# Flamingo gated attention and fp4 feed-forward: the layer-norm statistics of the attention part move from VectorE to ScalarE, three tiles ahead

## What was changed

VectorE's `bn_stats` and `bn_aggr` are gone from the steps. For tiles 2 and up ScalarE copies x to `xn` with a running sum, GpSimd makes the negated mean, ScalarE squares the centred rows with a running sum, and GpSimd makes variance, `rstd` and `shift` in four small operations. Step t now prepares tile t + 3 where it prepared t + 2. The loads of SyncE are as they were. `keep` and `hide` share memory with `E`, and two constants are set earlier.

```diff
@@ GpSimd
+            def row_mean(t, a):
+                pool.wait_ge(x_summed, t - 1)
+                nc.gpsimd.tensor_tensor(neg_mean[:, a, :], x_sum[:, a, :], K["minus_share"][:], ALU.mult).then_inc(negated, 1)
+
+            def row_rstd(t, a):
+                pool.wait_ge(squares_summed, t - 1)
+                nc.gpsimd.tensor_tensor(var[:, a, :], square_sum[:, a, :], K["share"][:], ALU.mult).then_inc(var_done, 1)
+                pool.wait_ge(var_done, t - 1)
+                nc.gpsimd.tensor_tensor(var_eps[:, a, :], var[:, a, :], K["eps"][:], ALU.add).then_inc(eps_added, 1)
+                pool.wait_ge(eps_added, t + 1)
+                wait_past(pool, xn_done, t - 1)
+                nc.gpsimd.tensor_tensor(rstd[:, a, :], var_eps[:, a, :], K["neg_half"][:], ALU.pow).then_inc(rstd_done, 1)
+                pool.wait_ge(rstd_done, t + 1)
+                nc.gpsimd.tensor_tensor(shift[:, a, :], neg_mean[:, a, :], rstd[:, a, :], ALU.mult).then_inc(shift_done, 1)
...
             def step(t, a, j):
-                if not isinstance(t, int) or t + 2 <= TILES:
-                    ln_rstd(t + 2, a)
+                norm = not isinstance(t, int) or t + 3 <= TILES
                 weight_divide(t + 1, 1 - a)
+                if norm:
+                    row_mean(t + 3, 1 - a)
                 pool.wait_ge(w_abs_done, t + 2)
+                if norm and not is_tile(t, 0):
+                    row_rstd(t + 3, 1 - a)
                 if past(t, 2):
                     residual(t - 2)
                 weight_round(t + 1, 1 - a)
...
@@ ScalarE
+            def row_sum(t, a, j):
+                if is_tile(t, TILES):
+                    act.wait_ge(x1_done, 1)
+                else:
+                    act.wait_ge(x_in[a], 16 * (j + 1))
+                act.wait_ge(xT_lo, t - 1)
+                nc.scalar.activation(xn[:, a, :], tile(t), ACT.Copy, accum_out=x_sum[:, a, :]).then_inc(x_summed, 1)
+
+            def row_square(t, a):
+                act.wait_ge(negated, t + 1)
+                nc.scalar.activation(squares[:], xn[:, a, :], ACT.Square, bias=neg_mean[:, a, :],
+                                     accum_out=square_sum[:, a, :]).then_inc(squares_summed, 1)
...
             def step(t, a, j):
...
+                if is_tile(t, 0):
+                    first_step(t, a)
+                else:
+                    norm = not isinstance(t, int) or t + 3 <= TILES
                     weight_high(t, slot(a, W_JOB))
+                    if norm:
+                        row_sum(t + 3, 1 - a, j + 1 + a)
+                    weight_abs(t + 1)
                     exp(t, 0)
-                    weight_abs(t + 1)
-                    if not isinstance(t, int) or t + 2 <= TILES:
-                        ln_apply(t + 2, a)
+                    if norm:
+                        row_square(t + 3, 1 - a)
                     q_high(t + 1, 1 - a, slot(a, Q_JOB))
                     o_high(t - 1, slot(a, OT_JOB))
...
+                    if ahead(t, 2):
+                        x_high(t + 2, slot(a, X_JOB))
+                    p_high(t, 0)
+                    if norm:
+                        row_apply(t + 3, 1 - a)
+                    exp(t, 1)
                     gate(t - 1, slot(a, WO_JOB))
+                    p_high(t, 1)
...
@@ VectorE
             def step(t, a, j):
                 first = is_tile(t, 0)
-                stat = not isinstance(t, int) or t + 2 <= TILES
-                if stat:
-                    ln_stats(t + 2, a, j + 1)
                 weight_amax(t + 1, 1 - a, j + a)
-                if stat:
-                    dve.wait_ge(stats_done, t + 3)
                 weight_scale(t + 1)
-                if stat:
-                    ln_moments(t + 2, a)
                 weight_inverse(t + 1, 1 - a)
```

More of the change, by code:

```diff
@@ L124, in build @@
             gates=sb("gates", [P, 2]), eps=sb("eps", [P, 1]), neg_half=sb("neg_half", [P, 1]),
+            share=sb("share", [P, 1]), minus_share=sb("minus_share", [P, 1]),
         )
@@ L150, in attention @@
         Vh, Vl = (sb(n, [P, BATCH, 2, BLKS * SLOTS, VW], F16) for n in ("Vh", "Vl"))
-        keep, hide = sb("keep", [P, BATCH, KEYS]), sb("hide", [P, BATCH, KEYS])
         kept, kept_inv, none = (sb(n, [P, BATCH]) for n in ("kept", "kept_inv", "none"))
@@ L158, in attention @@
             ("stats", 6), ("moments", 2), ("var_eps", 1), ("neg_mean", 1), ("rstd", 1), ("shift", 1)))
-        xn = sb("xn", [P, 2, D])
+        x_sum, square_sum, var = (sb(n, [P, 2, 1]) for n in ("x_sum", "square_sum", "var"))
+        xn, squares = sb("xn", [P, 2, D]), sb("x_squares", [P, D], BF16)
         xTh, xTl = sb("xTh", [P, KC * P], F16), sb("xTl", [P, KC * P], F16)
@@ L164, in attention @@
         E = sb("E", [P, 2, PADDED])
+        keep, hide = (E[:, i, 0:BATCH * KEYS].rearrange("p (b k) -> p b k", b=BATCH) for i in range(2))
         PTh, PTl = sb("PTh", [P, 2, PADDED], F16), sb("PTl", [P, 2, PADDED], F16)
@@ L223, in attention @@
             sem(n) for n in ("stats_done", "moments_done", "eps_added", "negated", "rstd_done", "shift_done", "xn_done"))
+        x_summed, squares_summed, var_done = sem("x_summed"), sem("squares_summed"), sem("var_done")
         xT_ps, xT_hi, xT_lo = sem("xT_ps"), sem("xT_hi"), sem("xT_lo")
@@ L296, in _ @@
             nc.gpsimd.memset(K["neg_half"][:], -0.5).then_inc(eps_set, 1)
+            nc.gpsimd.memset(K["share"][:], 1.0 / D).then_inc(eps_set, 1)
+            nc.gpsimd.memset(K["minus_share"][:], -1.0 / D).then_inc(eps_set, 1)
             nc.gpsimd.memset(Kh[:], 0.0).then_inc(zeroed, 1)
@@ L334, in residual @@
                 nc.gpsimd.tensor_tensor(tile(t), gated[:], tile(t), ALU.add).then_inc(x1_done, 1)
-            pool.wait_ge(eps_set, 2)
+            pool.wait_ge(eps_set, 4)
             ln_rstd(0, 0)
@@ L344, in _ @@
             weight_divide(0, 0)
+            row_mean(2, 0)
             pool.wait_ge(w_abs_done, 1)
             weight_round(0, 0)
+            row_rstd(2, 0)
             def step(t, a, j):
-                if not isinstance(t, int) or t + 2 <= TILES:
-                    ln_rstd(t + 2, a)
+                norm = not isinstance(t, int) or t + 3 <= TILES
                 weight_divide(t + 1, 1 - a)
+                if norm:
+                    row_mean(t + 3, 1 - a)
                 pool.wait_ge(w_abs_done, t + 2)
+                if norm and not is_tile(t, 0):
+                    row_rstd(t + 3, 1 - a)
                 if past(t, 2):
@@ L355, in step @@
                 weight_round(t + 1, 1 - a)
-            over_tiles(pool, step)
+                if is_tile(t, 0):
+                    row_rstd(3, 1)
+            over_tiles(pool, step, tail=2)
             residual(TILES - 2)
@@ L399, in values_high, with row_apply @@
                 nc.scalar.activation(Vh[:, i // 2, i % 2, :, DH], live[:, i // 2, :], ACT.Copy).then_inc(vals_hi, 1)
+            def row_sum(t, a, j):
[9 more added lines that the diff above has]
+                                     accum_out=square_sum[:, a, :]).then_inc(squares_summed, 1)
+            def row_apply(t, a):
+                act.wait_ge(shift_done, t + 1)
+                if is_tile(t, TILES):
+                    act.wait_ge(w_x_done, Z_JOB - 1)
+                nc.scalar.activation(w_raw[:, Z_JOB % 2, :] if is_tile(t, TILES) else xn[:, a, :], xn[:, a, :], ACT.Identity,
+                                     bias=shift[:, a, :], scale=rstd[:, a, :]).then_inc(xn_done, 1)
             def ln_apply(t, a):
                 act.wait_ge(shift_done, t + 1)
[L403 to L406, removed]
+                nc.scalar.activation(xn[:, a, :], tile(t), ACT.Identity,
                                      bias=shift[:, a, :], scale=rstd[:, a, :]).then_inc(xn_done, 1)
@@ L463, in _, with first_step @@
             nc.scalar.activation(gates_tanh[:], gates_in[:], ACT.Tanh).then_inc(tanhed, 1)
+            row_sum(2, 0, 1)
+            def first_step(t, a):
+                q_high(1, 1, slot(a, Q_JOB))
+                row_square(2, 0)
+                exp(0, 0)
+                row_apply(2, 0)
+                weight_abs(1)
+                values_high(0)
+                values_high(1)
+                split_high("o")
+                values_high(2)
+                values_high(3)
+                x_high(2, slot(0, X_JOB))
+                p_high(0, 0)
+                row_sum(3, 1, 1)
+                row_square(3, 1)
+                exp(0, 1)
+                act.wait_ge(gates_done, 1)
+                p_high(0, 1)
+                weight_high(0, slot(a, W_JOB))
+                row_apply(3, 1)
@@ L465, in step @@
             def step(t, a, j):
-                first = is_tile(t, 0)
-                if not first:
+                if is_tile(t, 0):
+                    first_step(t, a)
+                else:
+                    norm = not isinstance(t, int) or t + 3 <= TILES
                     weight_high(t, slot(a, W_JOB))
+                    if norm:
```

(30 more changed lines are left out.)

## The program it belongs to

```python
def _layernorm(x, axis=-1, eps=1e-05):
    m = jnp.mean(x, axis=axis, keepdims=True)
    v = jnp.var(x, axis=axis, keepdims=True)
    return (x - m) / jnp.sqrt(v + eps)

# x: (2, 2048, 512); ctx_1024: (2, 77, 512); 16 heads of 32; key mask (2, 77)
def _L0_xattn_ref(H, T, mask, Wq, Wk, Wv, Wo):
    q = shape(H @ Wq, Lq) * dph ** (-0.5)
    k, v = shape(T @ Wk, Lkv), shape(T @ Wv, Lkv)
    scores = jnp.einsum('bhqd,bhkd->bhqk', q, k) + ext      # ext hides masked keys
    attn = jax.nn.softmax(scores, axis=-1)
    out = jnp.einsum('bhqk,bhkd->bhqd', attn, v)
    return out.transpose(0, 2, 1, 3).reshape(B, Lq, INNER) @ Wo

# fp4_linear quantises both operands in blocks of 16 along the last axis; hidden size 1408
def _L0_ffn_ref(x, w_gate, w_up, w_down):
    h = jax.nn.silu(fp4_linear(x, w_gate)) * fp4_linear(x, w_up)
    return fp4_linear(h, w_down)

x = x + jnp.tanh(g_xattn[0]) * _L0_xattn_ref(_layernorm(x), ctx_1024, mask, Wq, Wk, Wv, Wo)
x = x + jnp.tanh(g_ffn[0]) * _L0_ffn_ref(_layernorm(x), w_gate, w_up, w_down)
```

## Baseline

| | |
|---|---|
| median of 3 runs | 1112.1 us |
| the profiled execution's own time, its span | 1112.26 us, 1110.4 us |
| granted clock of TensorE, mean | 0.991 |
| 180 to 300 us: busy TensorE, VectorE, ScalarE, GpSimd | 117.3, 104.6, 74.3, 83.7 us of 120 |
| from one `stats<-X` on VectorE to the next (199.55, 210.65 us) | 11.10 us |
| `bn_stats` and `bn_aggr` of a tile on VectorE, mean | 683 ns, 175 ns |
| `E<-E` (exp of half a tile) and `w_abs<-w_x` on ScalarE, mean | 717 ns, 614 ns |
| `xn<-X` (layer norm applied) on ScalarE, mean | 802 ns |

### Profiler output for the unedited kernel

One profiled execution on the slowest core, in us unless ns is written; L12 is line 12 of the kernel. 1 busy time (PEld: TensorE's weight loads), 2 busy tenths in 40 slices (PEclk: granted clock), 3 DMA queues, 4 the chain that ended last, 5 costly groups with the idle time before them and its releaser, 6 DMA issues.

```text
span 1110.4 us, 21818 instructions
## 1 busy us (share of the span) xinstructions
PE 1059.3 (95%) x7632; PEld 629.3 (57%) x7632; DVE 915.5 (82%) x1653; ACT 486.6 (44%) x837; POOL 456.0 (41%) x594
## 2 busy tenths in 40 slices
PE   3799999999999978899999999999999999999998
PEld 3777878787878743344444444444444444444444
DVE  6788888888888867888888878888888887888867
ACT  5456666666666634333333433333333343333221
POOL 4457676767676733223323322322332332233120
PEclk9899999999999999999999999999999999999999
DMA  6111111111111000322332232232223223223213
GB/s 207 40 41 55 40 54 41 53 42 55 49 45 42 25 1 19 62 64 45 62 63 54 45 71 64 45 71 64 45 60 63 57 45 71 64 45 71 64 37 81
DMA packets 144209, 61.68 MB, mean 56 GB/s; under 512 B 128283, under 2 KB 130587, under 8 KB 144181
## 3 DMA queue, kind: packets, MB, share of 16 engines
q1 hardware_dynamic: 143461, 61.22, 22.8%
q10 hardware_dynamic: 720, 0.09, 0.1%
HBM read 21.71 MB, written 8.39 MB: 27 GB/s over the span
## 4 chain that ended last, share of the span: by engine, by line
PE 59%; DVE 1%; ACT 1%; POOL 1%; issue 0%; DMA 0%; SPq 0%; ACTq 0%; POOLq 0%; DVEq 0%
PE down_ps L1527 20%; PE gate_ps L1504 19%; PE up_ps L1504 19%; PE late_ps L1544 1%; DMA hTl<-h_l 0%; DVE h_neg L1343 0%; ACT squares L1189 0%; ACT z L1195 0%; DVE z_x L1299 0%; DVE h_x L1337 0%; POOL f_rstd L1133 0%; ACT h_h L1224 0%; ACT row L1185 0%; DVE z_amax L1285 0%; SPq L1087 0%
## 5 line engine op out<-in xcount | busy, mean ns | idle before, releaser
L1146 POOL TENSOR_TENSOR h_q<-h_neg,h_nscale 128x768 f32<-128x768 f32 (+1 forms) x62 | 99.9, 1611 | 323.6 <-DVE h_neg L1343 323.6
L1504 PE MATMUL gate_ps<-Fh,zTh 128*128 128x512 f16 (+1 forms) x384 | 139.5, 363 | 3.5 <-ACT silu L1212 2.3
L1504 PE MATMUL up_ps<-Fh,zTh 128*128 128x512 f16 (+1 forms) x384 | 139.5, 363 | 2.3 <-DVE h L1320 2.3
L1504 PE MATMUL up_ps<-Fl,zTh 128*128 128x512 f16 (+1 forms) x384 | 139.5, 363 | 0.0
L1504 PE MATMUL gate_ps<-Fl,zTh 128*128 128x512 f16 (+1 forms) x384 | 139.4, 363 | 0.0
L1504 PE MATMUL up_ps<-Fh,zTl 128*128 128x512 f16 (+1 forms) x384 | 139.4, 363 | 0.0
L1504 PE MATMUL gate_ps<-Fh,zTl 128*128 128x512 f16 (+1 forms) x384 | 139.3, 363 | 0.0
L1320 DVE SCALAR_TENSOR_TENSOR h<-up_ps,silu 128x512 f32<-128x512 f32 (+1 forms) x96 | 62.0, 646 | 88.3 <-PE up_ps L1504 87.4
L1527 PE MATMUL down_ps<-Fh,hTh 128*128 128x512 f16 x341 | 129.9, 381 | 3.5 <-DMA hTl<-h_l 3.5
L1212 ACT ACTIVATE silu<-gate_ps 128x512 f32<-128x512 f32 (+1 forms) x96 | 53.5, 558 | 178.5 <-PE gate_ps L1504 178.4
L1527 PE MATMUL down_ps<-Fl,hTh 128*128 128x512 f16 x341 | 129.8, 381 | 0.0
(11 more groups left out here) (213 smaller groups left out, 2728.0 us busy)
## 6 DMA issues: line engine op xcount, KB each, us to landing
w_raw<-in_units SPq DMA_DIRECT2D x33, 256.0 KB, 2.8
X<-in_x SPq DMA_DIRECT2D x32, 256.0 KB, 2.7
out_x<-X SPq DMA_DIRECT2D x32, 256.0 KB, 2.3
X<-in_Wk SPq DMA_DIRECT2D x2, 512.0 KB, 8.3
X<-in_Wq SPq DMA_DIRECT2D x2, 512.0 KB, 9.6
X<-in_Wv SPq DMA_DIRECT2D x1, 1024.0 KB, 10.7
X<-in_Wo SPq DMA_DIRECT2D x1, 1024.0 KB, 11.0
hTh<-h_h SPq DMA_TRANSPOSE x34, 3.6
```

What stands on the lines that cost most here:

```text
L1146: nc.gpsimd.tensor_tensor(blocks(h_q[:, halves[i]]), blocks(h_neg[:, halves[i]]), block_scalars(h_nscale[:, half_blocks[i]], half_blocks[i ...
L1504: last = nc.tensor.matmul(dst[:, 0:width(c)].rearrange("p (u n) -> p u n", n=P), x[:, a, at], w[:, units + first:units + first + count, k, :],
```

## Forecast, written ahead of the run

A one-step loop through GpSimd's divide, the x load, ScalarE and GpSimd's rounding was to bound attention steps at 13.9 to 14 us against 11.1; 28 x 2.9 = 81 us, and a little for the first step, gave 1194 us, range 1178 to 1212.

## Measured

New time over old: 1.0742, so slower.

The changed kernel takes 1193.59 us, median of 6 runs (1192.96 to 1196.31), against 1111.13 us before, median of 6 runs (1110.08 to 1113.2). The ratio is 1.0742, 95% interval [1.0728, 1.0756]: 82.5 us slower.

What follows compares the result with a forecast made beforehand.

Steps and rivals of the forecast that it cites:

- The terms of the loop: Steady attention step: divide, request, landing, ScalarE's four instructions, small GpSimd operations, residual and rounding, hand-overs; 13.9 to 14 us against 11.1.
- the landing: In the attention step, a requested tile of x lands 2.6 us after its load is issued.
- The step count: Attention stage: some 28 steps wait for a load, 28 x 2.9 = 81 us.
- the reordered first step: Attention stage: expected to add a little more to the 81 us; no separate size given.
- The other side: Attention stage: tiles landed before ScalarE asks, loop about 11 us, VectorE's relief counts, about 1099 us; chance of faster 0.05.
- VectorE's relief: Attention step: 0.68 and 0.18 us of statistics leave VectorE; counts at up to 0.5 us in 28 steps if tiles landed.
- half microsecond of room on TensorE: Attention step: TensorE's own work would cap the gain from VectorE's lost statistics at about half a microsecond.

## Looking back

### Why the prediction of the size was right, and what in it was wrong

**Slower, 1194 us, range 1178 to 1212: measured 1193.59 us.** The main cause is that the kernel waits, in each attention step, for a load that it has itself just released. GpSimd's divide of a weight unit lets SyncE request the tile of x three ahead. Before the change that tile was first read a step later. The change moved its first reading three tiles ahead, into the same step, and left the request where it was. With each tile requested one step earlier, and nothing else altered, the changed kernel took 1110.81 us, ratio 0.9992 [0.9981, 1.0004] to the kernel before: the whole 82 us. The same earlier requests in the kernel before did nothing (1112.07 us, ratio 1.0002 [0.9989, 1.0014]).

**The terms of the loop.** The prediction said that GpSimd's divide, the load that it releases, ScalarE's reading of the tile and GpSimd's rounding behind it form a loop one step long. It added up divide, request, landing, ScalarE's four instructions, GpSimd's small operations, residual and rounding to 13.9 to 14 us against 11.1. The mean step is 14.01 us against 11.06. In one step of 14.32 us (divide at 209.56 us to divide at 223.88 us) the terms were: divide and request 1.41 as predicted; request to the start of the row sum 3.03 against 2.6 for the landing, the one term that was clearly short, though in the next step it was 2.69; ScalarE 2.56 against 2.5; small operations 1.36 against 1.4; residual and rounding 5.69 against 5.8; hand-overs 0.27 against 0.2. Such a sum works because every engine runs its instructions in program order, so each hand-over adds to the next. Two runs moved a term: the request of x behind that of the weight unit, 0.6 us a step in most steps, gave 1216.02 us; the absolute value and the exponential ahead of the row sum, out of the loop, gave 1174.53 us.

The Trainium skill, DMA: Bandwidth & Descriptors, Rules for kernel authors, says to issue a transfer early, compute, and wait on its semaphore late. The traces agree: requested in the same step as its reader the load costs 2.95 us a step, requested a step ahead it costs nothing.

**The step count and the first step.** The prediction took 28 steps at 2.9 us and a little more for the reordered first step. In the traces 27 steps are 2.95 us longer and the one ahead of them 2.15 us (13.28 against 11.13). The extra was not there: from its divide to the next the reordered first step is 3.07 us shorter (18.44 against 21.51). The last two steps, which load nothing, are 12.3 us long, 2.2 us more for both together than before (24.57 against 22.42), which the prediction did not have. That the whole came within half a microsecond of 1194 us is in part luck, as these small terms cancelled.

**The other side, 1099 us if the tiles had landed in time: wrong.** The condition was made true by the earlier requests, and the kernel took 1110.81 us. The step that failed is that VectorE's relief, the statistics taken off it, would then count, at up to 0.5 us in each of 28 steps. That needs steps of 10.6 us, and the prediction's own working puts the loop without request and landing at about 11 us, which forbids them. The size of that rest was right, though it takes another path than through the divide: from GpSimd's last rounding operation on a weight unit over TensorE's transposes of the result, ScalarE's copy of them and its four instructions, and GpSimd's small operations back to that rounding operation. In the trace of the changed kernel with early loads this is 11.15 us with no slack. In all 25 steps from 105 to 380 us TensorE began the transposes 0.11 or 0.12 us after the rounding ended; before the change the rounded weights lay ready 1.40 to 1.63 us ahead of them.

VectorE's relief would not have counted in the old kernel either. With the statistics cut to 64 of 512 columns there, which leaves out the rest of them, VectorE's statistics took 0.47 us less a step, the step went from 11.06 to 11.05 us, and the kernel took 1109.71 us, 0.23% less [0.11%, 0.34%]. Besides, the relief was eaten on VectorE itself in the changed kernel with early loads: two small `tensor_scalar` instructions, now beside GpSimd's rounding, went from 117 to 790 ns and from 182 to 360 ns. This was not what held the time: with the first of them moved away VectorE was 4.7 us less busy in 120 us, and the kernel took 1111.67 us. TensorE is busy 117 to 118 us of 120 in all of these. The prediction gave no working for its half microsecond of room on TensorE, and no run bears it out. Two things stay open, as no run tried them: whether TensorE's work is what sets the step of the kernel before, and how far the changed kernel with early loads would get if that loop of 11.15 us were shortened.

**The lower clock was a result.** In the changed kernel TensorE's granted clock was 0.94 from 180 to 300 us, and 1.00 again with the early loads.

### What to carry to other kernels

When a reader of data moves ahead by a step, look up what releases the load, not only whether the engines have room: if the release lies in the same step as the new reader, and the released work waits for that reader again, request and landing are added to every step. Walk round that loop in program order, add the terms from the trace, and compare with the present step. Then walk it once more without the load: what is left, here 11.15 us, is the shortest step that moving the load alone can give. Taking 0.47 us of work a step off an engine that is 87% busy gave 0.01 us here: cut the suspected work short in the old kernel first, a one-line edit that shows what a full move could bring.

### What the runs showed of the hardware that was not expected

**A small VectorE instruction can last as long as GpSimd's big one.** `w_out` (128 x 32, input and output in on-chip memory) took 117 ns before and 790 ns in the kernel with the early loads, where it ran from 209.36 to 210.19 us beside GpSimd's `w_q` from 209.09 to 210.15 us; moved behind the shift of the scores it took 171 ns. The Trainium skill, SBUF — State Buffer, Who interferes with whom, says that VectorE and GpSimd share one pair of ports under an exclusive lock, that `tensor_scalar` can take it, and that the one that comes second waits for the whole instruction of the first. The trace agrees: the small one ends 0.04 us after the big one.

**TensorE came back from a pause of 3 us at half clock.** In one step of the changed kernel it did nothing from 214.9 to 217.8 us. The granted clock fell within this pause, and TensorE worked through the next 4.6 us at 0.50, that is 1.2 GHz, and was at 1.00 again from 224 us. In these stretches of the changed kernel (start, length, busy us with counts of TensorE, its weight loads, VectorE, ScalarE, GpSimd; then the granted clock, the DMA share and GB/s):

```profile
210.00:213.90 3.90, 3.90 (x70) 3.85 (x69) 3.21 (x6) 0.60 (x1) 0.62 (x1) 1.00 0.39 131
214.90:217.80 2.90, 0.02 (x1) 0.00 (x0) 0.73 (x2) 2.62 (x6) 1.02 (x4) 0.85 0.00 0
217.90:222.50 4.60, 4.60 (x16) 2.85 (x17) 3.96 (x7) 2.61 (x4) 4.43 (x5) 0.50 0.00 0
223.90:227.00 3.10, 3.10 (x37) 2.68 (x36) 1.04 (x2) 1.28 (x2) 1.04 (x1) 1.00 0.26 53
```

It cost little here, as no term of that step's loop is TensorE's. The step after it, from 223.88 us, in which TensorE worked at 1.00, was 13.74 us long, 0.58 us shorter; 0.48 us of that are the request (0.21 against 0.35 us) and the time from the request to the row sum (2.69 against 3.03 us), which leaves 0.1 us for everything else, the clock included.
